# Nine instead of eleven score tiles a head pair on VectorE, and other places for the fold of the sums and the quantisation

## The diff under test

In even steps tile 5 leaves VectorE's list, in odd steps tile 6; both get the fourth pass on TensorE and are read from the bank by ScalarE. The late second exponential (`deferred`) moves from round 2 to round 0 of even steps. In odd steps the fold goes from round 0 to the end of round 1. For most pairs (`in_gates`) the quantised tile lies in two free rows of `gate` in place of `extra`, is scaled on ScalarE in round 0 instead of 1, and is rounded in rounds 0 and 2 instead of 1, 2 and 3. ScalarE's `copy_v` comes after `rectify`.

```diff
-    BY_VECTOR = ((0, 1, 2, 4, 5, 6, 7), (0, 2, 4, 6))
+    BY_VECTOR = ((0, 1, 2, 4, 6, 7), (0, 2, 4))
...
     def deferred(s, r):
-        return s % 2 == 0 and 0 < r < 3 and by_vector(s, 2 * r) and by_vector(s, 2 * r + 1)
+        return s % 2 == 0 and r < 3 and by_vector(s, 2 * r) and by_vector(s, 2 * r + 1)
+
+    def in_gates(n):
+        return 0 < n < NP - 2 and not (n % HP == HP - 2 and n // HP + 1 < B)
...
+        def quant_space(n):
+            if in_gates(n):
+                return gate[:, NT - 2, :], gate[:, NT - 1, :]
+            return extra[:, 2 * P:3 * P], extra[:, 3 * P:4 * P]
...
             def unscale(t):
                 act.wait_ge(block_inverses, t // NB + 1)
-                act.wait_ge(extra_read, number["quant", t])
+                act.wait_ge(extra_read, number["turn_x", t - 1] if in_gates(t) else number["quant", t])
                 for c in range(QBK):
-                    last = sa.activation(extra[:, 2 * P + c * QB:2 * P + (c + 1) * QB], xn[t // NB][:, t % NB, c * QB:(c + 1) * QB],
+                    last = sa.activation(quant_space(t)[0][:, c * QB:(c + 1) * QB], xn[t // NB][:, t % NB, c * QB:(c + 1) * QB],
                                          ACT.Copy, scale=blk_inv[:, t, c:c + 1])
...
# ScalarE's list
                 for r in range(4):
-                    if r == 0 and ahead and half == 1:
-                        copy_v(("v", n + 1, 1 if n > 0 else 0))
                     if s == 0:
                         copy_peaks(r, *fills(r)[0])
                     if paired(s, r) is not None:
                         rectify(*paired(s, r))
+                    if r == 0 and ahead and half == 1:
+                        copy_v(("v", n + 1, 1 if n > 0 else 0))
+                    if r == 0 and half == 1 and in_gates(n):
+                        unscale(n)
...
-                    if half == 1 and r == 1:
+                    if half == 1 and r == 1 and not in_gates(n):
                         unscale(n)
...
# VectorE's list
-                    if half == 1 and r == 3:
+                    if half == 1 and r == 3 and not in_gates(n):
                         quantise_tile(n, 3)
...
                         reduce_pair(*at)
+                    if half == 1 and r in (0, 2) and in_gates(n):
+                        quantise_tile(n, r)
+                        quantise_tile(n, r + 1)
                     if half == 1 and r == 1 and n > 0:
                         gate_argument(n - 1)
-                    if half == 1 and r == 2:
+                    if half == 1 and r == 2 and not in_gates(n):
                         quantise_tile(n, 1)
...
-                    if half == 1 and r in (1, 2):
+                    if half == 1 and r in (1, 2) and not in_gates(n):
                         quantise_tile(n, 2 * r - 2)
...
-                    if s > 0 and (half, r) in ((0, 3), (1, 0)):
+                    if s > 0 and (half, r) in ((0, 3), (1, 1)):
                         fold_sums(s - 1)
```

More of the change, by code:

```diff
@@ L1185, in quantise_tile @@
                     dve.wait_ge(unscaled, t + 1)
-                quantise(9 + 8 * t, part, None, quant[t % 2][:, :], extra[:, 2 * P:3 * P], extra[:, 3 * P:4 * P],
+                quantise(9 + 8 * t, part, None, quant[t % 2][:, :], *quant_space(t),
                          t, extra_read)
```

## The program it belongs to

```python
xn = layernorm(x)                                  # x: 4 x 1024 x 128
Q = (xn @ Wq).reshape(n, s, 16, 64); K, V likewise
attn = softmax(einsum('bshe,bthe->bsth', Q, K / 8), axis=2)
A = gelu(einsum('bsth,bthe->bshe', attn, V).reshape(n, s, 1024))
s = xn + A @ Wpost
# blocks of 32 columns: scale = max|block| / 7.5, values rounded to a 6-bit float grid
g = silu(quantised(xn) @ quantised(ffn_weight).T + ffn_bias)
out = x + s * g
```

## The kernel as it stood

| | |
|---|---|
| time, median of 3 (lowest to highest) | 1447.98 us (1446.24 to 1448.57) |
| the profiled execution: its own time, its span | 1441.19 us, 1439.4 us |
| TensorE matmuls busy | 1324.5 us (92%) |
| GpSimd busy | 1206.8 us (84%) |
| VectorE busy | 1088.1 us (76%) |
| ScalarE busy | 1007.3 us (70%) |
| granted TensorE clock, mean | 0.991 |
| idle of VectorE before the fold L1279, for GpSimd | 64.8 us in 29 waits |

### Profiler output for the unedited kernel

The page is one execution under the profiler, slowest core; times in us unless marked ns, Lnnn a source line. Parts: engine busy times, 40 slices in busy tenths (PEclk is TensorE's granted clock), DMA queues, the critical chain, the costliest instruction groups (busy, mean ns, idle before and its releaser), DMA issues.

```text
span 1439.4 us, 26849 instructions
## 1 busy us (share of the span) xinstructions
PE 1324.5 (92%) x9694; PEld 742.6 (52%) x9694; DVE 1088.1 (76%) x2216; ACT 1007.3 (70%) x1319; POOL 1206.8 (84%) x567
## 2 busy tenths in 40 slices
PE   8999899988999999997999989998899999999898
PEld 5555445545554444554555544554454455555378
DVE  7778778876887878776778777887688777787624
ACT  5677777765777777775677777776676877777582
POOL 3789888986888888987898888998688899989946
PEclk9999999999999999999999999999999999999999
DMA  2111111211111211121221121121112111111474
GB/s 79 32 40 54 54 61 54 63 54 39 54 62 40 62 55 56 59 62 32 62 60 51 44 60 55 41 61 62 31 54 62 32 41 47 47 46 26 163 259 134
DMA packets 110656, 88.19 MB, mean 61 GB/s; under 512 B 70462, under 2 KB 84542, under 8 KB 110524
## 3 DMA queue, kind: packets, MB, share of 16 engines
q1 hardware_dynamic: 110524, 86.48, 19.8%
HBM read 70.19 MB, written 16.25 MB: 60 GB/s over the span
## 4 chain that ended last, share of the span: by engine, by line
POOL 29%; PE 22%; DVE 19%; issue 16%; ACT 11%; POOLq 0%; ACTq 0%; DVEq 0%
POOL prob_sum L1081 28%; DVE probs L1274 8%; DVE att L1225 7%; PE scores L615 7%; PE acc L710 4%; ACT probs L923 4%; ACT att L909 2%; PE extra L496 2%; PE peaks L598 2%; PE peaks L576 2%; ACT extra L850 2%; PE scores L790 2%; PE scores L622 1%; DVE extra L1170 1%; DVE quant_tmp L1171 1%
## 5 line engine op out<-in xcount | busy, mean ns | idle before, releaser
L1081 POOL TENSOR_TENSOR prob_sum<-prob_sum,probs 128x1024 f32<-128x1024 f32 x384 | 918.5, 2392 | 122.1 <-ACT probs L923 87.4
L1274 DVE TENSOR_TENSOR probs<-scores,max_rep 128x1024 f32<-128x1024 f32 x348 | 423.6, 1218 | 101.6 <-PE scores L615 76.1
L710 PE MATMUL acc<-probs,vals 128*64 128x512 f32 x2048 | 494.7, 604 | 0.0
L923 ACT ACTIVATE probs<-probs 128x1024 f32<-128x1024 f32 x348 | 368.6, 1061 | 143.0 <-DVE probs L1274 142.8
L1225 DVE CUSTOM_DVE_ANT_0 att<-peaks,att 128x512 f32<-128x512 f32 x492 | 318.5, 684 | 38.2 <-PE peaks L576 38.2
L909 ACT ACTIVATE att<-peaks 128x1024 f32<-128x1024 f32 x246 | 251.2, 1021 | 83.5 <-PE peaks L598 83.2
L615 PE MATMUL scores<-q_hi,k_hi 64*128 64x512 f32 x1024 | 260.1, 401 | 4.8 <-DVE probs L1274 4.8
L923 ACT ACTIVATE probs<-scores 128x1024 f32<-128x1024 f32 x164 | 168.0, 1024 | 133.0 <-PE scores L622 126.4
L615 PE MATMUL scores<-q_lo,k_hi 64*128 64x512 f32 x1024 | 253.7, 394 | 0.0
L615 PE MATMUL scores<-q_hi,k_lo 64*128 64x512 f32 x1024 | 253.7, 393 | 0.0
L710 PEld LDWEIGHTS acc<-probs,vals 128*64 128x64 f32 x2048 | 128.6, 137 | 213.9 <-issue 198.8
(11 more groups left out here) (186 smaller groups left out, 1541.0 us busy)
## 6 DMA issues: line engine op xcount, KB each, us to landing
max_rep<-max_scratch SPq DMA_DIRECT2D x63, 512.0 KB, 3.9
inv_sum<-inv_scratch SPq DMA_DIRECT2D x128, 128.0 KB, 2.9
att_scratch<-att SPq DMA_DIRECT2D x48, 256.0 KB, 2.3
probs<-att_scratch SPq DMA_DIRECT2D x8, 512.0 KB, 4.4
max_scratch<-turned SPq DMA_DIRECT2D x252, 1.0 KB
split_back<-att_scratch SPq DMA_DIRECT2D x6, 512.0 KB, 5.0
sums<-sum_scratch SPq DMA_DIRECT2D x128, 8.0 KB, 2.1
max_rows<-max_scratch SPq DMA_DIRECT2D x126, 2.0 KB
```

The lines of the kernel that those rows point to most:

```text
L710: last = mm(acc[own[h], :], vals[(s // 2) % 2][:, j, own[h]], probs[j][:, h, :], start=(k == 0), stop=(k == KT - 1), tile_position=col[h])
L923: sa.activation(probs[j][:, :, :], src[:, :, :], ACT.Exp, scale=DH ** -0.5).then_inc(probs_ready, 1)
L1081: gp.tensor_tensor(prob_sum[s % 2][:, :, :], before[:, :, :], probs[order(s)[j]][:, :, :], ALU.add).then_inc(probs_summed, 1)
L1274: v.tensor_tensor(probs[j][:, :, :], scores[j % 2][:, :, :], max_rep[s % 2][:, :, :], ALU.subtract).then_inc(subtracted, 1)
```

## Expected

TensorE was taken as nearest the bound: 1.38 us won less 0.46 us gave 0.9 us a pair at best, taken as 0.6; over about 28 pairs 17 us, so 1431 us, range 1410 to 1453 us.

## Measured

New time over old: 1.176, so slower.

| | before | after |
|---|---|---|
| median | 1447.11 us (1444.09 to 1448.57, 4 runs) | 1703.35 us (1696.61 to 1704.25, 4 runs) |
| span of the profiled execution | 1439.4 us | 1700.7 us |
| TensorE busy | 1324.5 us | 1415.0 us |
| VectorE busy | 1088.1 us | 1287.2 us |
| ScalarE busy | 1007.3 us | 1006.8 us |

The ratio is 1.176 (95% interval 1.173 to 1.180): 256 us slower, where 17 us faster was forecast.

What follows compares the result with a forecast made beforehand.

Steps and rivals of the forecast that it cites:

- The first step: Steady part: TensorE, busy 38.53 of 40.40 us a pair, is nearest the bound; gain little more than its 1.87 us idle.
- The second: Odd steps, round 3: projection's 0.70 us late start goes; six small VectorE operations in round 0 may hold up an exponential.
- The third: Odd steps, round 0: VectorE's 2.00 us wait and 1.25 us fold leave the path, acting on TensorE's 0.68 us wait.
- The fourth: Two added TensorE passes a pair cost 0.23 us each, 0.46 us; two dropped VectorE subtractions of 1.19 us win nothing.
- The rival that the prediction named: ScalarE frees the scores' banks later, idle time only moves, 0.46 us of passes stay: 1463 us; slower by over 0.2%: 0.17.

## Looking back

### Why the prediction was wrong

The main cause: the change moves both buffers of the small quantisation operations from a bank (PSUM) to SBUF, so that all their inputs lie in SBUF, where VectorE has to wait for the GpSimd instruction under way. In the kernel before GpSimd is at work 84% of the time, mostly in additions of 2.39 us. The nine operations took 13.1 us a pair in place of 2.7 us. The change of space alone, at unchanged places, made the kernel 1646 us against 1446 us; the changed kernel with these tiles back in the bank and at their old places took 1435 us. With each GpSimd addition cut in two the longest of the nine took 1.34 us in place of 2.46 us, and the kernel 1603 us in place of 1703 us.

- The first step: TensorE is nearest to the bound, and the change can win little more than its 1.87 us of idle time a pair. Right as a bound on what may be won: with the rounding left out and each of its nine operations replaced by a block maximum of 0.29 us, a pair took 38.50 us and TensorE had no idle time in it (1406 us in all, against 1442 us before). It says nothing on what may be lost. TensorE's idle time went up to 10.23 us a pair.
- The second: with the tile in `gate` and finished in round 2 the late start of the projection goes, and the six small operations now in round 0 may at most hold up an exponential. This is the step that failed. The only such operation in its rows took 0.29 us, with its input in the bank, and the prediction put no other price on the row of `gate`; it allowed about 0.3 us a pair for the whole, where the nine cost 10.5 us more. In the trace after, round 0 holds the chain for 8.5 us (704.52 to 713.03), round 2 for 6.15 us (720.96 to 727.11). TensorE waited 5.90 us for the reduction behind the first and 4.29 us ahead of the projection behind the second, the very two waits of 0.68 and 0.70 us that were to go. Nor did moving the tile out of `extra` free the projection: it still waits for the last of the nine, by the bank's counter, and began 0.10 us after it in all 26 pairs.
- The third: the fold a round later takes a wait of 2.00 us and the fold's 1.25 us off the path. Wrong on its own: with the fold alone moved the kernel took 1469.6 us against 1442.2 us. With nine tiles on VectorE, two added passes, the late exponential moved and another order on ScalarE beside it, the kernel took 1435.2 us against 1445.9 us. The nine tiles were not run alone, so how this gain divides stays open.
- The fourth: two more fourth passes cost 0.46 us a pair, two fewer subtractions are worth nothing by themselves. The passes are in the kernel of 1435 us, which was faster than before, so they don't explain a loss. What the later fold cost alone (27 us) was more than made good there. The lighter VectorE is one candidate for that, the moved work of ScalarE another; no run parts them, so that the lighter VectorE is worth nothing is neither shown nor ruled out.
- The rival that the prediction named, the banks released later by ScalarE (1463 us), is ruled out by the same 1435 us, in which ScalarE reads those banks as in the changed kernel. What came true was not among its rivals.
- The clock is a second-order effect. After TensorE had stood idle for 4 to 6 us it was granted at 0.50 for some us. TensorE was busy 3.1 us a pair longer; less 0.46 us for the two passes, about 2.7 us of the 11.5 us in all are put down to it, an estimate. In the kernels near the time of before its mean was 0.977 to 0.991.

The trace of before held a sign. VectorE's subtraction of keys, one of its operations with both inputs in SBUF in the steady part, had this line (minimum, median and maximum in ns):

```profile
L1218 DVE TENSOR_TENSOR early_diff<-k_hi x24: 650/652/2462, 50.9 to 1017.6; 128x512 fp32r<-128x512 f32 x24
```

Its worst case is 1.8 us over its median. Six of the 24 took 0.97 to 2.46 us, and these six are the ones that began while a GpSimd instruction ran. Operations with an input in a bank hardly vary: the quantisation's clamp took 291 to 293 ns in all 32 tiles.

The page "SBUF — State Buffer" of the Trainium skill, section "Who interferes with whom", states the rule: a VectorE instruction with two SBUF inputs contends with a GpSimd instruction that reads SBUF, the later one waiting until the earlier is done, and one with at most one SBUF input outside the two-port modes doesn't. All traces here agree with that rule: up to 2.46 us beside an addition of 2.4 us, 1.3 us beside one of 1.29 us, 0.29 us with one input in the bank.

### What to carry to other kernels

Price an operation by a row in which its inputs lie where they will lie; before moving a VectorE tile from PSUM to SBUF beside a busy GpSimd, count how many of the operations would lose their only PSUM input, and multiply by the length of a GpSimd instruction, not by their own. In a chain of small dependent operations each one can wait anew; keeping one input of each in a bank, or using operations with one SBUF input such as the block maximum tried here, avoids it; the clamp, with one SBUF input too, did wait. When a buffer leaves a shared bank, look also whether its operations still signal that bank's counter. A wait of this kind is inside the durations and in no waits view: look for a minimum far under the median on one line, or a maximum far over it, or for VectorE busy longer with less to do.

### What was not expected of the hardware

- VectorE lost the race again and again. In one pair the second long operation (L1183) ended at 709.90 and the next (L1185) began at 709.93, but GpSimd's next addition had begun at 709.89. Four operations in a row took 0.52, 2.43, 2.35 and 2.44 us, so three dependent VectorE instructions in a row each waited for nearly a whole GpSimd instruction. It is settled by hundredths of a us: where only the space was changed, the third of the nine began in the gap of 0.14 us between two additions of GpSimd, 0.02 to 0.03 us ahead of the second, and took 0.29 us in all 26 tiles.
- The clamp (one tensor input and two constants) waits as the two-input operations do: median 2.43 us from `gate`, and 0.226 us at least, less than the 0.292 us it takes from the bank. The same section of the Trainium skill's page "SBUF — State Buffer" counts this operation among those that can enter a two-port mode, and the quicker minimum agrees.
- A reduction with its one input in SBUF never waited: 279 to 289 ns in 225 cases, 206 of them begun while GpSimd was at work, and the fold of `prob_sum`, 128x1024, has a mean of 1.23 us in the changed kernel against 1.24 us before.
- GpSimd pays hardly anything: its additions have a mean of 2.386 us after and 2.392 us before.
